# Complex-state attention: the scanned rows of a step laid side by side across a bank edge

## The diff under test

The rows of a step now lie one behind the other, tile by tile, the real and the imaginary row of a tile together. The four tiles of bank 4 are at its end and the four of bank 5 at its start, so that the 400 columns are contiguous across the edge of the two banks. One scan goes over all 400 columns, from PSUM to the state bank. The carried columns are written by one operation instead of two, as are the first ones of a head. The decays are spread by one copy a head instead of two. `back` and `decays` have the same order; the matmuls read and write by it.

```diff
--- before.py
+++ after.py
@@ -456,13 +456,21 @@
 
         return range(2 * n + TILES - 1 + (n == 0), 2 * n + TILES + 1) if n < LEAD - TILES + 1 else range(n + LEAD, n + LEAD + 1)
 
+    def blocks_flat():
+
+        return g.ps[:, BLOCK_BANK:BLOCK_BANK + 2, :].rearrange("p b c -> p (b c)")[:, BANK - SCANNED:BANK + SCANNED]
+
     def rows_of_blocks():
 
-        return g.ps[:, BLOCK_BANK:BLOCK_BANK + 2, 0:SCANNED].rearrange("p x (k a c) -> p x k a c", k=2, c=ROW)
+        return blocks_flat().rearrange("p (x a k c) -> p x a k c", x=2, k=2, c=ROW)
+
+    def first_columns():
+
+        return blocks_flat().rearrange("p (t k c) -> p t k c", k=2, c=ROW)[:, :, :, 0:TERMS]
 
     def rows_of_state():
 
-        return g.ps[:, STATE_BANK, 0:2 * SCANNED].rearrange("p (x k a c) -> p x k a c", x=2, k=2, c=ROW)
+        return g.ps[:, STATE_BANK, 0:2 * SCANNED].rearrange("p (t k c) -> p t k c", k=2, c=ROW)
 
     with ExitStack() as ctx:
         s = Stage(nc, ctx, "phz")
@@ -470,8 +478,8 @@
         q_rep = [s.sb(f"q_rep{p}", [DIM, SPANNED]) for p in range(2)]
         u = [s.sb(f"u{p}", [DIM, TILES, SPANNED]) for p in range(2)]
         driven = [s.sb(f"driven{p}", [DIM, 2, TILES, SPAN]) for p in range(2)]
-        back = [s.sb(f"back{p}", [DIM, 2, 2, HALF_TILES, SPAN]) for p in range(2)]
-        decays = [s.sb(f"decays{p}", [DIM, 2, 2, HALF_TILES, ROW]) for p in range(2)]
+        back = [s.sb(f"back{p}", [DIM, 2, HALF_TILES, 2, SPAN]) for p in range(2)]
+        decays = [s.sb(f"decays{p}", [DIM, TILES, 2, ROW]) for p in range(2)]
         z = [s.sb(f"z{p}", [DIM, TILES, SPANNED]) for p in range(2)]
         head_out = s.sb("head_out", [DIM, 2, FRAMES])
         same_k = s.sb("same_k", [DIM, HEADS, FRAMES])
@@ -548,7 +556,8 @@
                         for side in range(2):
                             rows = slice(side * HALF, (side + 1) * HALF)
                             to = 1 - side if x else side
-                            ins = nc.tensor.matmul(rows_of_blocks()[to * HALF:(to + 1) * HALF, x, :, :, TERMS:], g.ident[rows, rows],
+                            ins = nc.tensor.matmul(rows_of_blocks()[to * HALF:(to + 1) * HALF, x, :, :, TERMS:].rearrange("p a k c -> p k a c"),
+                                                   g.ident[rows, rows],
                                                    driven[n % 2][rows, :, x * HALF_TILES:(x + 1) * HALF_TILES, p:SPAN:STRIDE], start=(p == 0),
                                                    stop=(p == STRIDE - 1))
                 ins.then_inc(paired, 1)
@@ -564,7 +573,7 @@
                             rows = slice(side * HALF, (side + 1) * HALF)
                             to = 1 - side if x else side
                             ins = nc.tensor.matmul(out[to * HALF:(to + 1) * HALF, :].rearrange("p (a c) -> p a c", c=SPAN),
-                                                   g.ident[rows, rows], back[n % 2][rows, x, part, :, :], start=(part == 0),
+                                                   g.ident[rows, rows], back[n % 2][rows, x, :, part, :], start=(part == 0),
                                                    stop=(part == 1))
                 ins.then_inc(z_ready, 1)
 
@@ -690,11 +699,8 @@
             def spread_decay(h):
 
                 wait_from(act, scanned, (h - 1) * SPANS)
-                for x in range(2):
-                    tiles = slice(h * TILES + x * HALF_TILES, h * TILES + (x + 1) * HALF_TILES)
-                    ins = nc.scalar.copy(decays[h % 2][:, x, :, :, TERMS:], g.r2[:, tiles].unsqueeze(1).unsqueeze(3)
-                                         .broadcast_to([DIM, 2, HALF_TILES, BLOCKS]))
-                ins.then_inc(decay_ready, 1)
+                nc.scalar.copy(decays[h % 2][:, :, :, TERMS:], g.r2[:, h * TILES:(h + 1) * TILES].unsqueeze(2).unsqueeze(3)
+                               .broadcast_to([DIM, TILES, 2, BLOCKS])).then_inc(decay_ready, 1)
 
             def read_v_rep(group):
 
@@ -871,8 +877,8 @@
             for p in range(2):
                 nc.vector.memset(q_rep[p][:, FRAMES:], 0.0)
                 nc.vector.memset(u[p][:, :, FRAMES:], 0.0)
-                nc.vector.memset(decays[p][:, :, :, :, 0:1], 0.0)
-                ins = nc.vector.memset(decays[p][:, :, :, :, 1:TERMS], 1.0)
+                nc.vector.memset(decays[p][:, :, :, 0:1], 0.0)
+                ins = nc.vector.memset(decays[p][:, :, :, 1:TERMS], 1.0)
             ins.then_inc(pads_set, 1)
             dve.wait_ge(pads_set, 1)
 
@@ -887,43 +893,36 @@
                     k_rep[h % 2][:, :], ALU.add, ALU.mult).then_inc(u_done, 1)
 
             def scan(n):
-                for x in range(2):
-                    ins = nc.vector.tensor_tensor_scan(
-                        g.ps[:, STATE_BANK, x * SCANNED:(x + 1) * SCANNED],
-                        decays[n // SPANS % 2][:, x, :, :, :].rearrange("p k a c -> p (k a c)"),
-                        g.ps[:, BLOCK_BANK + x, 0:SCANNED], 0.0, ALU.mult, ALU.add)
-                ins.then_inc(scanned, 1)
+                nc.vector.tensor_tensor_scan(
+                    g.ps[:, STATE_BANK, 0:2 * SCANNED],
+                    decays[n // SPANS % 2][:, :, :, :].rearrange("p t k c -> p (t k c)"),
+                    blocks_flat(), 0.0, ALU.mult, ALU.add).then_inc(scanned, 1)
 
             def turn(n):
                 h, c = divmod(n, SPANS)
                 pair, side = divmod(h, 2)
                 dve.wait_ge(scanned, n + 1)
                 wait_from(dve, z_ready, n - 1)
-                shape = [DIM, 2, 2, HALF_TILES, BLOCKS, STRIDE]
-                blocks = rows_of_state()[:, :, :, :, TERMS - 1:ROW - 1].unsqueeze(5).broadcast_to(shape)
+                shape = [DIM, TILES, 2, BLOCKS, STRIDE]
+                blocks = rows_of_state()[:, :, :, TERMS - 1:ROW - 1].unsqueeze(4).broadcast_to(shape)
                 turns = g.turn_tab[pair % TABLES][:, :, side * TILES:(side + 1) * TILES, :].rearrange(
-                    "p k (x a) (m q) -> p x k a m q", x=2, q=STRIDE)
-                tt(back[n % 2][:, :, :, :, :].rearrange("p x k a (m q) -> p x k a m q", q=STRIDE), blocks, turns, ALU.mult
+                    "p k t (m q) -> p t k m q", q=STRIDE)
+                tt(back[n % 2][:, :, :, :, :].rearrange("p x a k (m q) -> p (x a) k m q", q=STRIDE), blocks, turns, ALU.mult
                    ).then_inc(turned, 1)
 
             def carry(n):
                 h, c = divmod(n, SPANS)
                 pair, side = divmod(h, 2)
                 dve.wait_ge(paired, n + 2)
-                ends = rows_of_state()[:, :, :, :, ROW - 1].rearrange("p x i a -> p x a i")
-                for o in range(2):
-                    ins = tt(rows_of_blocks()[:, :, o, :, 0:TERMS], ends,
-                             g.carry[pair % TABLES][:, o, :, side * TILES:(side + 1) * TILES].rearrange("p i (x a) -> p x a i", x=2),
-                             ALU.mult)
-                ins.then_inc(carry_step, 1)
+                ends = rows_of_state()[:, :, :, ROW - 1].unsqueeze(2).broadcast_to([DIM, TILES, 2, TERMS])
+                turns = g.carry[pair % TABLES][:, :, :, side * TILES:(side + 1) * TILES].rearrange("p o i t -> p t o i")
+                tt(first_columns(), ends, turns, ALU.mult).then_inc(carry_step, 1)
 
             def first_of(h):
 
                 dve.wait_ge(paired, h * SPANS + 1)
-                for x in range(2):
-                    tiles = slice(h * TILES + x * HALF_TILES, h * TILES + (x + 1) * HALF_TILES)
-                    ins = nc.vector.tensor_copy(rows_of_blocks()[:, x, :, :, 0:TERMS], g.first_terms[:, :, tiles, :])
-                ins.then_inc(carry_step, 1)
+                nc.vector.tensor_copy(first_columns(), g.first_terms[:, :, h * TILES:(h + 1) * TILES, :].rearrange(
+                    "p k t i -> p t k i")).then_inc(carry_step, 1)
 
             def with_q(n):
                 h, c = divmod(n, SPANS)
```

## The computation

```python
kv = jnp.einsum('blhi,blhj->blhij', k, v)
mag = jnp.abs(phazor)
ph = (phazor / mag * jnp.exp(-mag)).astype(jnp.complex64)
t = jnp.arange(length, dtype=jnp.float32)[:, None, None, None]
prog = jnp.power(ph[None], t)
filt = prog * phazor_init[None]
...
conv = jnp.fft.ifft(filt_fft[None] * kv_fft, axis=1)[:, :length]
last = jnp.broadcast_to(last_conv_init[None], (batch, H, DQKV, DQKV))
conv_with_past = conv + last[:, None] * prog[None] * ph[None, None]
out_h = jnp.einsum('blhi,blhij->blhj', q, conv_with_past.real)
out = out_h.reshape(batch, length, H * DQKV) @ wout_w.T + wout_b
```

## Baseline

| what | value |
|---|---|
| median of 3 runs | 659.13 us (657.47 to 661.82) |
| the profiled execution, its own time | 663.61 us |
| its span on the slowest core | 661.8 us |
| VectorE busy over the span | 475.1 us (72%) |
| TensorE matmuls busy over the span | 552.7 us (84%) |
| GpSimd busy over the span | 256.8 us (39%) |

### Its profile

How to read it: one execution, slowest core, us unless ns; L and a number is a source line. 1 busy time by engine, 2 the same in 40 slices (tenths; PEclk the granted TensorE clock), 3 DMA queues, 4 the chain that set the end, 5 groups by cost and what they waited for, 6 DMA issues and landing times. The chain is left out here.

```text
span 661.8 us, 11507 instructions; the slowest of 8 cores (656.4 to 661.8 us)
## 1 busy us (share of the span) xinstructions
PE 552.7 (84%) x4164; PEld 325.0 (49%) x4164; DVE 475.1 (72%) x1024; ACT 311.5 (47%) x730; POOL 256.8 (39%) x288
## 2 busy tenths in 40 slices
PE   6868889899898678995388889999899467787997
PEld 3534444444444446562144446778744311136786
DVE  7657999999999973637999994478462699903312
ACT  4451965745740003416465560444115399964542
POOL 5796899987875610101466660111300000000000
PEclk9978999999999998877588888899778855558999
DMA  6002100000010003800000000000430000000000
GB/s 132 18 10 83 60 13 14 8 19 2 1 25 1 2 2 118 290 0 0 0 1 0 0 1 0 1 1 1 130 127 1 0 1 0 1 0 1 1 1 12
DMA packets 12970, 17.91 MB, mean 27 GB/s; under 512 B 6417, under 2 KB 11506, under 8 KB 12146
## 3 DMA queue, kind: packets, MB, share of 16 engines
q1 hardware_dynamic: 12914, 17.18, 8.7%
HBM read 15.48 MB, written 0.19 MB: 24 GB/s over the span
## 5 line engine op out<-in xcount | busy, mean ns | idle before, releaser
L769 POOL TENSOR_TENSOR phz_driven<-phz_u,phz_drive 128x736 f32<-128x736 f32 x64 | 103.3, 1619 | 27.8 <-PE ps L551 24.9
L566 PE MATMUL ps<-phz_back,ident 64*64 64x184 f32 x1024 | 55.2, 329 | 17.1 <-DVE phz_z L936 16.2
L551 PE MATMUL ps<-phz_driven,ident 64*64 64x184 f32 x1024 | 58.5, 342 | 11.9 <-POOL phz_driven L769 8.3
L891 DVE TENSOR_TENSOR_SCAN ps<-phz_decays,ps 128x200 f32<-128x200 f32 x128 | 66.5, 566 | 2.5
L1300 POOL TENSOR_TENSOR ssm_h<-ssm_u,ssm_b_lane 128x734 f32<-128x734 f32 x32 | 51.7, 1618 | 31.9 <-ACT ssm_b_lane L1280 25.6
L1955 PE MATMUL ps<-wave_wav,wave_pick 128*32 128x367 f32 x256 | 42.8, 819 | 22.5 <-ACT wave_wav L1978 22.5
L906 DVE TENSOR_TENSOR phz_back<-ps,phz_turn 128x736 f32<-128x736 f32 x64 | 59.2, 925 | 2.2
L539 PE MATMUL ps<-normed,phz_v_lanes 128*128 128x367 f32 x128 | 56.9, 532 | 3.2 <-DVE phz_u L886 3.0
L551 PEld LDWEIGHTS ps<-phz_driven,ident 64*64 64x64 f32 x1024 | 35.1, 135 | 47.8 <-POOL phz_driven L769 24.6
L176 ACT ACTIVATE phz_prod<-phz_turn,phz_starts 128x46 f32<-128x46 f32 x224 | 52.2, 326 | 6.5 <-POOL phz_turn L113 6.3
L1233 PE MATMUL ps<-ssm_hc,ident 128*128 128x367 f32 x128 | 55.0, 563 | 0.0
(11 more groups left out here) (442 smaller groups left out, 1022.9 us busy)
## 6 DMA issues: line engine op xcount, KB each, us to landing
moe_w<-in_moe_w SPq DMA_DIRECT2D x4, 2048.0 KB
moe_w<-in_moe_w SPq DMA_DIRECT2D x2, 1024.0 KB, 6.8
phz_drive<-phz_drive SPq DMA_DIRECT2D x16, 92.0 KB, 2.3
phz_wk<-in_wk_w SPq DMA_DIRECT2D x1, 512.0 KB
phz_wq<-in_wq_w SPq DMA_DIRECT2D x1, 512.0 KB
moe_gamma<-in_moe_gamma SPq DMA_DIRECT2D x1, 512.0 KB
moe_b<-in_moe_b SPq DMA_DIRECT2D x1, 512.0 KB
tok_w<-in_tok_kernel SPq DMA_DIRECT2D x1, 256.0 KB, 3.6
```

Source lines behind the costliest of these rows:

```text
L551: ins = nc.tensor.matmul(rows_of_blocks()[to * HALF:(to + 1) * HALF, x, :, :, TERMS:], g.ident[rows, rows], driven[n % 2][rows, :, x * HAL ...
L566: ins = nc.tensor.matmul(out[to * HALF:(to + 1) * HALF, :].rearrange("p (a c) -> p a c", c=SPAN), g.ident[rows, rows], back[n % 2][rows, x ...
L769: nc.gpsimd.tensor_tensor(driven[n % 2][:, :, :, :], u[h % 2][:, :, c * SPAN:(c + 1) * SPAN].unsqueeze(1).broadcast_to(shape), g.drive_tab ...
L891: ins = nc.vector.tensor_tensor_scan(g.ps[:, STATE_BANK, x * SCANNED:(x + 1) * SCANNED], decays[n // SPANS % 2][:, x, :, :, :].rearrange(" ...
```

## Measured

Run time went down by 1.3%.

The changed kernel took 655.55 us (median of 19 runs, 645.28 to 664.14), against 659.23 us of the kernel before in the same sessions (19 runs). The ratio is 0.9874, with a 95% interval of 0.9836 to 0.9913: 8.3 us less, between 5.7 and 10.8. In some executions of either kernel one die shows a lower granted clock and takes longer; every ratio in this document leaves these out, so it says more than the two medians.

What follows compares the result with a forecast made beforehand. VectorE was taken to set the time where the change acts. Scan and carry save 0.12 us a step, 7.7 us over 64 steps, giving 651.4 us; with 0.6 us given back, 652.0 us, between 648.0 and 658.0 us 8 times in 10.

Steps and rivals of the forecast that it cites:

- VectorE sets the time: In two stretches of the attention, VectorE is busy 25.20 and 25.47 of 26.00 us, its operations following with hardly a gap.
- The scan term: Per attention step, two scans of 200 elements, 1.04 us together, become one of 400 taking 982 ns: 0.06 us less.
- The carry term: Per attention step, two carries of 16 elements, 0.25 us together, become one of 32 taking at most 192 ns: 0.06 us less.
- The give-back: Where GpSimd or TensorE is nearly full in the attention, a little of the gain is lost: 0.6 us.
- The way to a slower kernel: Turn multiply's new table order or scan across bank's edge costs 0.25 us more a step: about 668 us; slower by over 1%: 0.10.

## Review

### Why the prediction was right, and where its sizes were off

The main cause of the measured outcome is that VectorE, which sets the pace of the attention, spends about 0.10 us less on each of the 64 steps, because a scan and a carry operation fewer have to be started. The seventh head of 8 steps fell from 24.29 to 23.52 us, which is 0.096 us a step. With the new layout but both pairs kept, the kernel took 1.0013 of the time before (0.9963 to 1.0064); with the scan alone joined 0.9959; with the carry alone joined 0.9957; with both 0.9902 in the same session and 0.9874 (0.9836 to 0.9913) over the 19 first runs. Compared at like clock, core for core, the joined scan brought 2.1 us, the joined carry 2.7 and both 4.8 us, and the layout alone nothing.

- **That VectorE sets the time held.** It was busy 25.20 and 25.47 of 26 us in two stretches of the attention, and from the fourth to the seventh head all or nearly all that its step lost came off the head (0.74 to 0.77 of 0.77 us). The Trainium skill, in Perfetto Trace Analysis, "Optimizing Scalar/DVE Operations", advises larger operations where the engine is saturated; the trace agrees, both in the condition and in the outcome.
- **The scan term was too large.** The two scans of a step, 1.04 us together, were to become one of 0.982 us, 0.06 us less; one scan of 400 elements took 0.995 us, and joining the scans alone shortened a step by 0.045 us. The price of an element, 2.08 ns, had been read as the slope between a scan of 200 and one of 734, and the longer one writes to another memory than the scan in question. Between 200 and 400 elements of the scan itself the slope is (995 - 566) / 200 = 2.15 ns, and the difference over 200 elements is the missing 13 ns. Whether it comes from the other memory or from the edge of the bank that the joined scan crosses, no run separates. By the Trainium skill, DVE: opcode table, instruction layouts, handler registers and perf-mode slots, "Datapath and trigger behaviour", the built-in scan runs at half throughput; the trace fits, with 2.15 ns an element for the scan against at most 924 / 736 = 1.26 ns for the turn multiply, a factor of at least 1.7.
- **The carry term of 0.06 us came out, by two small errors that cancel.** The two carries of a step, 0.25 us together, were to become one of at most 192 ns; it took 204 ns, so the turn multiply's 1.26 ns was no upper bound for an element of the carry (178 ns for 16 elements and 204 for 32 in the new order make 1.6 ns). But the pair had grown to 0.26 us in the new order, and joining it alone brought 0.06 us a step. The new order itself costs 0.008 us a step (24.29 to 24.36 us for the head with the layout alone), which the prediction left out. The sum a step was thus 0.096 and not 0.12 us, 6.2 us over 64 steps where 7.7 had been forecast.
- **The give-back was named, but put at 0.6 us, and is 1.3.** Where GpSimd or TensorE is nearly full, some of the gain was to be lost. The second head grew from 25.60 to 25.93 us, where the step's saving should have taken 0.77 us off it; the third missed 0.22 us. VectorE's busy time between 84 and 110 us fell from 25.20 to 24.23 us, for it waits there for matmuls that wait for GpSimd, 24.36 us busy. With 1.6 us of GpSimd's work left out near the end of the second head, and with it GpSimd's 0.67 us wait for ScalarE's copy of the queries, the second head fell by 0.96 us in the changed kernel, but by only 0.29 us in the one before. That returns 0.67 of the 1.10 us lost in the second head; behind one of its steps a VectorE wait of 0.25 us for GpSimd's product is still left, and the rest is not accounted for. TensorE, named as the other possible limit at 24.00 of 26 us, was none: with 24.37 us busy there, the fourth to seventh head still kept their gain.
- **The way to a slower kernel did not come about.** It was feared that the turn multiply, which reads its table in a new order, or the scan across the bank's edge would cost 0.25 us more a step. The turn multiply takes 924 ns (925 before), and the joined scan shows no price of the edge beyond the 13 ns named above. The Trainium skill, in Advanced Engine Details and Errata, "The Read-Write Bubble", says that one instruction may read several PSUM banks on TRN2; the trace agrees: the joined scan reads 200 columns in each of two banks, in 995 ns.
- **The total was 652.0 us forecast, 7.1 us less; that it lies so near the measured 8.3 us is in part luck.** Two sizes were off, 6.2 us of gross gain for 7.7 and 1.3 us of give-back for 0.6. What is left, 4.9 us, agrees with the traces (about 4.5 us up to the last scan) and with the cores at like clock (4.8 and 5.0 us). The measured 8.3 us (5.7 to 10.8) and 6.5 us (2.8 to 10.1) lie higher; the second interval holds 4.9, the first begins above it. The time is that of the slowest of eight cores, and a core whose granted clock is 0.81 between 345 and 415 us takes about 10 us longer behind the attention, in kernels with and without the joined operations. In the runs of the changed kernel behind the first ratio, the slowest core had a mean granted clock below 0.89 in 2 of 9. Behind the second ratio that was so in 10 of 19 runs of the kernel before and in 4 of 7 of the changed one. An uneven draw can thus make up the 3 us over what the operations save. That it did is not shown, for the cores of the kernel before in the first runs are not on record.

### What to carry to other kernels

On a saturated engine, joining two operations saves what their pair takes in the timeline less what one large one takes, and not the difference of the sums of busy time: 45 ns for this scan, where the sums of busy time suggest 137. Take the price of an element from the operation itself at two sizes, or from the nearest one in memory and layout: the slope read from a scan into another memory was 13 ns short over 200 elements. Before adding up a small saving over all steps, look for stretches where the next engine is as full as the first (here 24.87 us of GpSimd beside 25.20 us of VectorE in 26 us): there the saving can be lost. And where the slowest of eight cores sets the time and their clocks differ, compare cores at like clock: here that gave 4.8 us, where the ratio of whole runs gave 6.5 and 8.3.

### What had not been expected of the hardware

Between 345 and 415 us, in a stage that the change doesn't touch, TensorE's granted clock was 1.00 on some cores, that is its upper level of 2.4 GHz throughout, and 0.81 on others, which lies between that and the lower level of 1.2 GHz. On core 3 of the kernel before it read 0.81 in each of ten stretches of 7 us. It was 0.81 on all eight cores in the profile before, and 1.00 on all eight with the layout alone. In the changed kernel cores 0 and 1 had 0.81 and the other six 1.00. The stages behind the attention took 409.0 us on core 3 of the kernel before and 399.3 us with the layout alone. Little of that can arise in this stretch, for VectorE was busy all the time from 345 to 387 us at either reading; on core 3 the clock was lower before this stretch too, 0.81 against 1.00 between 270 and 290 us. No run here shows what decides it; TensorE's matmuls were busy 60.80 us of those 70 us at 0.81 and 55.32 at 1.00.

The end of the attention depends on the clock as well: from the last scan to the attention's last operation it took 7.6 us where the granted clock was 1.00, 8.6 to 8.8 us at 0.80 or 0.81, and 10.5 us at 0.67 or 0.68, in every kernel.
